# A graph attention layer with a routed feed-forward on one core: queries by two fp32r products, gathers indexed from the full table, late stages tile by tile

## The chip, the core and the metric

The kernel runs on one core of a Trainium2 chip. A core has five engines, each with its own instruction queue: PE (TensorE, matmuls and transposes), DVE (VectorE), ACT (ScalarE), POOL (GpSimd) and SP (SyncE, which here only issues DMAs). They meet at semaphores written out by hand in the kernel. The metric is the device time of one execution in microseconds, the median of several.

## What is computed

3125 nodes of 256 numbers (`D`), 8 heads of 32 (`DH`), and a fixed list of 53125 edges sorted by their target `dst`. Cut to what matters, on one device:

```
xn = layernorm(x)
qkv = xn @ W_qkv + b_qkv                              # per head q, k, v
scores = (k[src] * q[dst]).sum(-1) / sqrt(32)         # per edge and head
ex = exp(scores - segment_max(scores, dst)[dst])
message = segment_sum(v[src] * (ex / denom[dst]), dst)
gnn = concat([xn, message]) @ W_out + b_out
mix = (q' @ (k'^T v' / N)) @ Wfc.T + bfc              # linear attention over all nodes, q', k', v' from xn
x1 = x + gnn + mix
h = layernorm(x1)
logits = h @ gate_w + gate_b;  probs = softmax(logits);  idx = argmax(probs)
pos = place of the node among those with its idx, in order;  kept = pos < C      # C = ceil(1.25 N / 8) = 489
buf[idx, pos] = h                                     # 8 experts x C rows
y = (relu(buf @ w1 + b1) @ w2 + b2)[idx, pos] * prob * kept
return x1 + nan_to_num(y)
```

An expert's hidden width is 1024.

## The kernel before

All of it is fp32 in and out. A value `a` is carried as a high part rounded to a shorter format (fp32r, or bf16) and a low part, the rest; a product is then `hi*hi + hi*lo + lo*hi`, three matmuls (the `products` helper, L1876).

Four stages run one after the other, with a barrier between them.

**`project_stage`** (0 to about 154 us) goes over 25 tiles of 128 nodes: layer norm, transposes, q, k and v. k and v go to a table in HBM, `kv_tab`. q stays in SBUF in three bf16 parts, `q3`, whose 768 bf16 per node share their place with the sums `acc` of later (`accq`). ACT writes the first part, DVE the rest `q_rest`, and POOL the other two parts.

**`edge_stage`** (155 to about 804 us) works on slots, 128 edges each, all of one tile of target nodes. A batch is 4 slots (`BS`), a chunk 4 batches (`BC`, 16 slots, `CH`), and there are 110 batches. What each engine does in a batch:

- POOL (L868): four gathers, each of 128 rows of k and v (128x512) by an indirect DMA into a ring, `kv`. The row numbers come from `index`, a copy that DVE makes per chunk out of the full table `src_step` (`stage`, L997), for which POOL waits at the start of each chunk.
- DVE: `one_hot` (`hotT`, bf16, 128x512, L1005), the product `prod` = k * q (L1088), its sums per head `scores` (L1096), and `weighted` = v * probs (L1024), these three over 1024 numbers per partition; once per chunk the running maximum over the edges of a node (`fwd`, L1041, and others).
- PE: `expand` (L1151) makes each edge's q, `ps_q`, as the product of the one-hot with q's parts: 4 slots x 3 parts. `turn_hot` (L1197) turns the one-hot, `add_up` (L1202, L1206) adds `weighted` up by node, and the scores are turned to rows and back in each chunk (L1161, L1189).
- ACT: `take_hot` (L933) copies the turned one-hot to fp32, `take_sums` (L937) puts the probabilities beside the weighted v, and `flush` (L943) copies finished sums to `acc`.

`over` runs the batches with the first and last of them written out and a loop between, in the order `body` gives on each engine. In batches 0 to 4 `mixes` adds the products of mix's small weight matrices.

**`sublayer_stage`** goes over 25 tiles: POOL makes the message (sum over denominator, L1390), PE turns it (L1402) and ACT and DVE split it, PE does three groups of products into `ps_o` (L1414 from the normed x, L1417 bias, L1426 message), DVE adds the residual x1 and takes its statistics (`bn_stats`).

**`expert_stage`**, when all tiles are done: mean and variance, one `pow` on POOL in two pieces (L1583), h normalised, 26 tiles turned on PE (L1837) for the gate's products (L1849), logits (L1704), softmax and choice on DVE and ACT for all tiles at once, counts of nodes per expert by a product with a triangle of ones, the row of each node `to_row` (L1755), and then POOL's 25 scatters of h's rows to `x_buf` in HBM (L1607). Then eight experts. SP loads the expert's rows back, PE turns them (L1864), ACT and DVE split them (L1650, L1763). In the hidden part, eight columns of 128 (`FT`), PE makes 12 products a column into `ps_h`, ACT makes `hid` and `hid_hi` (L1659, L1661), DVE `hid_lo` (L1780). In the output part, four quarters of 128 rows (`CT`), PE makes 24 products a quarter into `ps_y`, DVE adds the bias (`y_sum`, L1797), ACT scales by the probability (`y_w`, L1680), DVE cleans it of NaN and infinities (`y_neg`, `y_fin`, `yb`, L1803 to L1814), and POOL adds the rows into the output (L1620). ACT also makes the high parts of the weights: w1's (L1627) ahead of the next expert, and w2's two halves (L1631) between the hidden columns of the expert that uses them, since `w2_hi` has one buffer.

## Time and profile before

| | before |
|---|---|
| median of 3 runs | 1182.94 us (1181.19 to 1189.39) |
| the profiled execution | 1183.58 us, span 1181.8 us |
| mean granted TensorE clock | 0.908 of full |
| PE busy | 974.0 us (82%), 5857 instructions |
| DVE busy | 778.7 us (66%), 1479 |
| POOL busy | 618.7 us (52%), 639 |
| ACT busy | 460.2 us (39%), 1146 |
| gathers (`kv`, L868) | 440, 465.4 us busy |
| `expand` (`ps_q`, L1151) | 1320 products |
| `add_up` (`ps_acc`, L1202) | 880 products |
| an expert's products (L1876) | 192 |

Busy times are those of the profiled execution, and shares are shares of its span. The median stands for the kernel's time; the spans and starts of all rows below belong to the profiled execution, whose own time is 0.64 us above the median. A busy engine is not yet the one that sets the pace; that is read stage by stage.

### The profile page before, as it was taken

What the parts mean: (1) busy time and instruction counts of PE and PEld (TensorE: products, weight loads), DVE (VectorE), ACT (ScalarE), POOL (GpSimd) and SP (SyncE); (2) the same over time, 40 slices, a digit from 0 to 9 for tenths busy, and PEclk for the clock granted to TensorE, in tenths of its full rate; (3) what the DMA queues carried; (4) which work ended last, traced back from release to release, by engine and by line L of the source; (5) the groups of instructions that cost most, each with busy time, mean ns of one, the idle gap of its engine ahead of it and who ended that gap; (6) DMA issues with size and microseconds to landing.
All of it is one profiled execution on the core that took longest, in us unless ns stands there. A gap on an engine that the chain in (4) does not pass through costs nothing. (4 is left out here: it accounts for less than half of the span.)

```text
span 1181.8 us, 22987 instructions
## 1 busy us (share of the span) xinstructions
PE 974.0 (82%) x5857; PEld 736.4 (62%) x5857; DVE 778.7 (66%) x1479; ACT 460.2 (39%) x1146; POOL 618.7 (52%) x639
## 2 busy tenths in 40 slices
PE   3988757988988988988988988988988049999996
PEld 2766535665665665665665665656878038888885
DVE  4526336888888888888888888752452217777775
ACT  1312202444444444444444444452112026665563
POOL 4522356777777777777777777601230522222232
PEclk9998978999999999999999999886985559999998
DMA  6452676777777667677677777503332213454430
GB/s 217 154 109 105 206 249 197 206 211 229 213 221 223 199 204 233 203 219 222 206 215 224 211 212 225 166 1 108 108 100 100 92 51 99 114 141 130 107 77 2
DMA packets 90855, 192.36 MB, mean 163 GB/s; under 512 B 18100, under 2 KB 46393, under 8 KB 90750
## 3 DMA queue, kind: packets, MB, share of 16 engines
q0 software_dynamic: 41200, 120.02, 35.8%
q1 hardware_dynamic: 47268, 68.63, 18.3%
q10 hardware_dynamic: 2282, 2.37, 0.6%
q8 instruction: 57, 0.93, 0.3%
q14 instruction: 48, 0.39, 0.1%
HBM read 166.08 MB, written 28.66 MB: 165 GB/s over the span
## 5 line engine op out<-in xcount | busy, mean ns | idle before, releaser
L868 POOL DMA_INDIRECT kv<-kv_tab,index x440 | 465.4, 1058 | 154.1 <-issue 132.9
L1202 PE MATMUL ps_acc<-weighted,hot 128*128 128x264 f32 x880 | 296.1, 444 | 9.1 <-ACT weighted L937 2.3
L943 ACT ACTIVATE accq<-ps_acc x441 | 172.4, 391 | 321.2 <-PE ps_acc L1206 228.1
L1151 PE MATMUL ps_q<-accq,hotT 128*128 x1320 | 192.7, 289 | 67.0 <-issue 20.5
L1151 PEld LDWEIGHTS ps_q<-accq,hotT 128*128 128x128 bf16 x1320 | 126.8, 99 | 114.9 <-issue 75.8
L1202 PEld LDWEIGHTS ps_acc<-weighted,hot 128*128 128x128 f32 x880 | 139.5, 199 | 56.9 <-issue 35.8
L1088 DVE TENSOR_TENSOR prod<-kv,ps_q 128x1024 f32<-128x1024 f32 x110 | 133.9, 1217 | 43.3 <-issue 25.6
L1620 POOL DMA_INDIRECT out_dram<-yb,token x32 | 51.1, 1596 | 170.3 <-DVE yb L1814 170.3
L1024 DVE TENSOR_TENSOR weighted<-kv,probs 128x1024 f32<-128x1024 f32 x110 | 133.9, 1217 | 8.3 <-PE ps_acc L1206 5.2
L1096 DVE TENSOR_REDUCE scores<-prod 128x32 f32<-128x1024 f32 x110 | 133.2, 1211 | 2.9
L1206 PE MATMUL ps_acc<-ident 128*128 128x2 bf16 x440 | 74.5, 169 | 1.2 <-ACT accq L943 0.7
L1876 PE MATMUL ps_y<-w_hi,hid_hi 128*128 128x256 f32 x256 | 73.3, 286 | 0.3 <-DVE w_lo L1774 0.3
L1876 PE MATMUL ps_y<-w_hi,hid_lo 128*128 128x256 f32 x256 | 72.5, 283 | 0.0
L1876 PE MATMUL ps_y<-w_lo,hid_hi 128*128 128x256 f32 x256 | 72.2, 282 | 0.0
L1206 PEld LDWEIGHTS ps_acc<-ident 128*128 128x128 bf16 x440 | 44.0, 100 | 44.5 <-issue 29.2
L707 PE MATMUL ps_qkv<-w_part,xnT_now 128*128 128x384 f32 x300 | 69.4, 368 | 0.0
L1780 DVE TENSOR_TENSOR hid_lo<-hid,hid_hi 128x512 fp32r<-128x512 f32 x64 | 43.5, 689 | 36.8 <-ACT hid_hi L1661 36.6
L933 ACT ACTIVATE hot<-ps_hot 128x512 f32<-128x512 bf16 x110 | 65.3, 594 | 1.5 <-PE ps_hot L1197 0.7
L1876 PE MATMUL ps_h<-xbT_hi,w_hi 128*128 128x490 f32 x128 | 53.9, 421 | 13.6 <-ACT hid_hi L1661 11.1
L1390 POOL TENSOR_TENSOR msg<-accq,rden 128x256 f32<-128x256 f32 x25 | 16.4, 661 | 86.9 <-PE ps_T L1402 44.4
L707 PEld LDWEIGHTS ps_qkv<-w_part,xnT_now 128*128 128x128 f32 x300 | 53.5, 200 | 4.6 <-issue 4.6
L1876 PE MATMUL ps_h<-xbT_hi,w_lo 128*128 128x490 f32 x128 | 50.4, 394 | 0.0
(295 smaller groups left out, 1585.1 us busy)
## 6 DMA issues: line engine op xcount, KB each, us to landing
w_raw<-in_L_ffn_w_dram SPq DMA_DIRECT2D x16, 1024.0 KB, 5.3
rel_wide<-rel_rows SPq DMA_DIRECT2D x28, 512.0 KB, 5.8
kv<-kv_tab,index POOLq DMA_INDIRECT x440, 4.1
xnT_rows<-xnT_now SPq DMA_DIRECT2D x25, 256.0 KB, 2.3
kv_tab<-kv SPq DMA_DIRECT2D x25, 256.0 KB, 2.0
xT<-xnT_rows SPq DMA_DIRECT2D x25, 256.0 KB, 2.7
x_buf<-kv SPq DMA_DIRECT2D x8, 520.0 KB, 7.9
xb<-x_buf SPq DMA_DIRECT2D x8, 520.0 KB, 4.9
```

The lines of the kernel that those rows point to most:

```text
L707: pe.matmul(ps_qkv[:, n % 2, a, 0:W3], xnT_now[:, n % 3, x_part * KD + k, :], w_parts[w_part][:, k, a * W3:(a + 1) * W3], start=(x_part + ...
L868: pool.indirect_dma_start(kv[:, BS * g % RING + m, :], None, kv_tab, bass.IndirectOffsetOnAxis(ap=index[:, g // BC % 2, column:column + 1] ...
L933: act.activation(hot[:, g % 2, :], turned_hot, ACT.Copy).then_inc(hot_ready, 1)
L943: act.activation(t["acc"][:, tile, :], ps_acc[:, bank, 0:W], ACT.Copy).then_inc(flushed, 1)
L1024: dve.tensor_tensor(weighted[:, g % 2, :, :].rearrange("p s (h c) -> p s h c", c=DH + 1)[:, :, :, 0:DH], values(ring(g)), probs[:, g // BC ...
L1088: dve.tensor_tensor(by_head(prod[:, :, :]), keys(ring(g)), by_head(ps_q[:, :, :]), ALU.mult)\
L1096: dve.tensor_reduce(scores[:, g // BC % 2, g % BC * BS * H:(g % BC + 1) * BS * H] .rearrange("p (s h) -> p s h", h=H), by_head(prod[:, :, ...
L1151: last = pe.matmul(ps_q[:, m, :], hotT[:, g % BODY, m * P:(m + 1) * P], t["q3"][:, bass.ds((steps[m] >> 4) + part * D, D)], start=(part == ...
L1202: pe.matmul(ps_acc[:, bass.ds(bank, 1), 0:W], hot[:, (at.first - SUM) % 2, m * P:(m + 1) * P], weighted[:, (at.first - SUM) % 2, m, :], st ...
L1206: pe.matmul(ps_acc[:, bass.ds(fresh, 1), W:W + 2], t["ident16"][:, :], t["ident16"][:, 0:2], start=True, stop=True, skip_group_check=True) ...
L1620: pool.indirect_dma_start(out, bass.IndirectOffsetOnAxis(ap=token[:, j, q:q + 1], axis=0), yb[:, j, q, :], None, bounds_check=N - 1, oob_i ...
L1876: last = pe.matmul(out_ps, a, b, start=(n == 0), stop=(n == len(passes) - 1))
```

## The change

Three things are changed together.

**q in two fp32r parts.** `q2` holds two fp32r parts of q per node in place of three bf16 ones. ACT writes the first and DVE the rest, and POOL's two operations per tile in `project_stage` go. The sums `acc` get a place of their own, `xacc`. Both sides of the product are fp32r now: ACT copies each batch's one-hot to `hotR`, a batch ahead. `expand` then makes 4 x 2 products a batch.

**Gathers indexed from the full table.** POOL takes its row numbers straight from `src_step`; `index`, DVE's `stage` and POOL's wait for it go.

**Late stages by tiles.** The two late stages become one, `late_stage`. During the last three batches of edges, PE and ACT multiply the gate into the weights (`gate_turns`, `gate_products`, `gate_of_bias`), so that the tile products give the raw gate values in 8 or 16 further columns of `ps_o`; the 26 turned tiles and gate products go. From these, from each tile's mean and 1/std, and from the statistics, DVE gets the logits. Routing runs in five groups of five tiles: logits two tiles after a group's last, choice three after, rows five after; ACT normalises h tile by tile, and POOL scatters tiles of earlier groups between the messages. x is loaded again by tiles. In the experts, which are now written out in place of a loop, w2's high part gets two buffers and its two copies move behind the first two quarters of the expert before; the cleaning of a quarter comes after the next quarter's bias (`add_bias`, `clean`), and the last quarter's after the next expert's first hidden column.

The core of the diff:

```diff
@@ expand, on PE
-                        for part in range(3):
-                            last = pe.matmul(ps_q[:, m, :], hotT[:, g % BODY, m * P:(m + 1) * P],
-                                             t["q3"][:, bass.ds((steps[m] >> 4) + part * D, D)],
-                                             start=(part == 0), stop=(part == 2))
+                        for part in range(2):
+                            last = pe.matmul(ps_q[:, m, :], hotR[:, g % 2, m * P:(m + 1) * P],
+                                             t["q2"][:, bass.ds((steps[m] >> 4) + part * D, D)],
+                                             start=(part == 0), stop=(part == 1))
@@ the batch on ACT
+                def copy_one_hot(g):
+                    act.wait_ge(hotT_ready, g + 1)
+                    if g >= 2:
+                        act.wait_ge(q_ready, g - 1)
+                    act.activation(hotR[:, g % 2, :], hotT[:, g % BODY, :], ACT.Copy).then_inc(hotR_ready, 1)
...
+                    if first + 1 < BATCHES:
+                        copy_one_hot(first + 1)
@@ the gathers, on POOL
-                    if g % BC == 0:
-                        pool.wait_ge(staged, at.chunk(1, 1))
-                        pool.sem_inc(issued, 1)
...
-                                                    ap=index[:, g // BC % 2, column:column + 1], axis=0))\
+                                                    ap=t["src_step"][:, column:column + 1], axis=0))\
@@ the last batches, on PE
+                def gate_turns():
+                    pe.wait_ge(prod_done, BATCHES)
+                    for k in range(KD):
+                        for row, w in ((k, t["mix_rhs"]), (KD + k, t["wo_msg"])):
+                            for j in range(KD):
+                                last = pe.transpose(ps_q[:, row, j * P:(j + 1) * P], w[:, j, k * P:(k + 1) * P],
+                                                    t["ident"][:, :])
...
@@ late_stage on POOL
+                for n in range(2, NB):
+                    message(n)
+                    g = group_that_ended(n, 3)
+                    if g is not None:
+                        roots(g)
+                    allowed = max((b for a, b in GROUPS if b + 8 <= n), default=0)
+                    if sent < allowed:
+                        scatter(sent)
...
@@ late_stage on DVE
+                for n in range(NB):
+                    if n + 1 < NB:
+                        lower(n + 1)
+                    take_out(n)
+                    if n:
+                        statistics(n - 1)
+                    if n >= 2:
+                        aggregate(n - 2)
...
+                    for phase, later in ((to_logits, 2), (to_choice, 3), (to_rows, 5)):
+                        g = group_that_ended(n, later)
+                        if g is not None:
+                            phase(g)
@@ an expert on ACT
+                    scale_y(e, 0)
+                    if e + 1 < X:
+                        act.wait_ge(w2_in, 16 * (e + 2))
+                    for q in range(1, CT):
+                        if e + 1 < X and q <= 2:
+                            high_w2(e + 1, q - 1)
+                        scale_y(e, q)
@@ an expert on DVE
+                        if f == 0 and e:
+                            clean(e - 1, CT - 1)
+                        if f in (3, 5):
+                            low_w2(e, f // 4)
...
+                    for q in range(CT):
+                        add_bias(e, q)
+                        if q:
+                            clean(e, q - 1)
```

`to_logits` is ten small operations on DVE over a group's 5 tiles x 8 experts, `to_choice` seven and an accompanying one, `to_rows` nine; `roots` on POOL is an add and a `pow` for 5 tiles. Each hands over to the next by a semaphore.

How the order moves, at three places. First ACT in the edge steps, at the start of a chunk; before:

```order
L933 ACTIVATE hot<-ps_hot 128x512
L937 ACTIVATE weighted<-probs 128x32
L917 ACTIVATE rise<-run_f,run_b 8x1
L919 ACTIVATE rises<-ident,rise 8x8
L943 REGISTER_ALU
L943 ISA
L943 REGISTER_ALU
L943 ACTIVATE accq<-ps_acc 128x264
```

The same place now:

```order
L945 ACTIVATE hot<-ps_hot 128x512
L955 ACTIVATE weighted<-probs 128x32
L951 ACTIVATE hotR<-hotT 128x512
L929 ACTIVATE rise<-run_f,run_b 8x1
L931 ACTIVATE rises<-ident,rise 8x8
L961 REGISTER_ALU
L961 ISA
L961 REGISTER_ALU
L961 ACTIVATE xacc<-ps_acc 128x264
```

The new copy `hotR` stands ahead of the batch's flushes (`xacc`, before `accq`).

Second POOL behind the gathers. Before, messages, norm and scatters stand apart:

```order
L1390 TENSOR_TENSOR msg<-accq,rden 128x256 x25
L1335 UNCONDITIONAL_BRANCH
L1576 UNCONDITIONAL_BRANCH
L1578 MEMSET minus_half 128x26
L1580 TENSOR_SCALAR var_eps<-mv 128x26
L1583 TENSOR_TENSOR rstd<-var_eps,minus_half 128x4
L1583 TENSOR_TENSOR rstd<-var_eps,minus_half 128x22
...
L1607 DMA x_buf<-h,to_row 4096x260 x25
```

Now, for the last tiles of the loop and behind it (the message's buffer bears the name of the one whose place it shares, `xb`):

```order
L1551 TENSOR_TENSOR xb<-xacc,rden 128x256
L1559 TENSOR_SCALAR var_eps<-mv 128x5
L1561 TENSOR_TENSOR rstd<-var_eps,minus_half 128x5
L1568 DMA x_buf<-h,to_row 4096x260
L1551 TENSOR_TENSOR xb<-xacc,rden 128x256
L1568 DMA x_buf<-h,to_row 4096x260
L1602 MEMSET hid 128x2x23
L1568 DMA x_buf<-h,to_row 4096x260 x3
L1607 MEMSET hid_hi 128x8x23
L1559 TENSOR_SCALAR var_eps<-mv 128x5
L1561 TENSOR_TENSOR rstd<-var_eps,minus_half 128x5
L1568 DMA x_buf<-h,to_row 4096x260 x10
```

Scatters (`x_buf`) moved among the messages; ten of the 25 stand behind the last group's root.

Third ACT in an expert. Before, between hidden columns, and after them:

```order
L1661 ACTIVATE hid_hi<-ps_h,b1T 128x489
L1631 ACTIVATE w_hi<-w_raw 128x1024
L1654 REGISTER_ALU
L1659 ISA
L1659 ACTIVATE hid<-ps_h,b1T 128x489
L1661 ACTIVATE hid_hi<-ps_h,b1T 128x489
L1631 ACTIVATE w_hi<-w_raw 128x1024
...
L1627 ACTIVATE w_hi<-w_raw 128x1024 x2
L1677 REGISTER_ALU
L1680 ACTIVATE y_w<-y_sum,xb 128x256
```

Now (`w_hi` is the name of w1's and w2's high parts alike):

```order
L1709 ACTIVATE hid<-ps_h,b1T 128x489
L1711 ACTIVATE hid_hi<-ps_h,b1T 128x489
L1693 ACTIVATE xbT_hi<-ps_T 128x512 x2
L1651 ACTIVATE w_hi<-w_raw 128x1024 x2
L1699 ACTIVATE y_w<-y_sum,xb 128x256
L1655 ACTIVATE w_hi<-w_raw 128x1024
L1699 ACTIVATE y_w<-y_sum,xb 128x256
L1655 ACTIVATE w_hi<-w_raw 128x1024
L1699 ACTIVATE y_w<-y_sum,xb 128x256 x2
L1709 ACTIVATE hid<-ps_h,b1T 128x489
```

The two copies of w2 left the hidden columns and stand between the scalings of `y`.

## Rows read from the trace of the kernel before

**Rows 1.** Table by stretches: busy us (instructions) of each engine.
```profile
core 0: us, PE busy (x) PEld busy (x) DVE busy (x) ACT busy (x) POOL busy (x), PEclk, DMA share, GB/s
...
200.00:764.00 564.00, 499.52 (x3195) 346.81 (x3195) 468.74 (x738) 248.11 (x732) 434.07 (x408) 0.96 0.72 214
...
804.00:874.00 70.00, 65.50 (x400) 57.17 (x400) 30.96 (x78) 11.27 (x29) 16.44 (x25) 0.83 0.32 95
874.00:964.00 90.00, 35.38 (x167) 33.92 (x167) 23.09 (x93) 11.34 (x19) 31.99 (x39) 0.51 0.33 109
964.00:1171.00 207.00, 194.69 (x1206) 169.65 (x1207) 145.10 (x303) 125.77 (x203) 47.80 (x30) 0.98 0.37 96
```

**Rows 2.** Waits, 200 to 770 us: engine, what, releaser: us idle, times, longest.
```profile
POOL kv L868 <- issue: 123.8, 403, 1.3
...
DVE fwd L1041 <- PE ps_acc L1161: 46.8, 25, 3.2
...
POOL kv L868 <- DVE weighted L1024: 7.4, 5, 2.0
```

**Rows 3.** The line of the gathers: shortest/median/longest ns, from when to when.
```profile
L868 POOL DMA_INDIRECT kv<-kv_tab,index x440: 940/946/2236, 154.8 to 762.9; - x147
```

**Rows 4.** Timeline of PE, tile loop: start us, us, instruction [idle before <-releaser].
```profile
811.55 1.65 PE L1426 MATMUL ps_o<-wo_parts,msgT 128*128 128x256 f32 x6 [0.51 <-DVE msgT L1360]
...
815.47 1.63 PE L1426 MATMUL ps_o<-wo_parts,msgT 128*128 128x256 f32 x6
...
866.23 0.96 PE L1426 MATMUL ps_o<-wo_parts,msgT 128*128 128x256 f32 x6
...
868.44 0.96 PE L1426 MATMUL ps_o<-wo_parts,msgT 128*128 128x256 f32 x6
...
872.66 0.97 PE L1426 MATMUL ps_o<-wo_parts,msgT 128*128 128x256 f32 x6
```

**Rows 5.** Timelines of POOL, DVE and PE from the norm to the first expert.
```profile
878.96 3.84 POOL L1583 TENSOR_TENSOR rstd<-var_eps,minus_half 128x22 f32<-128x22 f32 x1
...
912.20 0.38 DVE L1704 TENSOR_TENSOR logits<-ps_s,gate_bias 128x208 f32<-128x208 f32 x1 [22.08 <-PE ps_s L1849]
...
920.69 0.18 DVE L1747 TENSOR_SCALAR kept<-pos 128x26 f32<-128x26 f32 x1
...
922.21 0.18 DVE L1755 CAST to_row<-row_f 128x26 int32<-128x26 f32 x1
...
923.38 1.49 POOL L1607 DMA_INDIRECT x_buf<-h,to_row  x1 [38.60 <-DVEq L1756]
...
954.56 0.97 POOL L1607 DMA_INDIRECT x_buf<-h,to_row  x1 [0.30 <-issue]
...
964.49 0.77 PE L1876 MATMUL ps_h<-xbT_hi,w_hi 128*128 128x490 f32 x1 [2.09 <-DVE xbT_lo L1763]
```

**Rows 6.** Timelines of PE and ACT: two experts' hidden columns.
```profile
1047.27 0.49 PE L1876 MATMUL ps_h<-xbT_hi,w_hi 128*128 128x490 f32 x1 [0.70 <-ACT hid_hi L1661]
...
1048.20 1.07 ACT L1631 ACTIVATE w_hi<-w_raw 128x1024 fp32r<-128x1024 f32 x1
...
1073.01 0.49 PE L1876 MATMUL ps_h<-xbT_hi,w_hi 128*128 128x490 f32 x1 [0.89 <-ACT hid_hi L1661]
```

**Rows 7.** Timelines of PE and ACT: products and a one-hot copy.
```profile
404.47 0.60 ACT L933 ACTIVATE hot<-ps_hot 128x512 f32<-128x512 bf16 x1
...
421.13 1.79 PE L1151 MATMUL ps_q<-accq,hotT 128*128 x12
...
1043.01 0.28 PE L1876 MATMUL ps_y<-w_hi,hid_hi 128*128 128x256 f32 x1
...
1043.73 0.39 PE L1876 MATMUL ps_h<-xbT_hi,w_hi 128*128 128x490 f32 x1
...
1046.19 0.38 PE L1876 MATMUL ps_h<-xbT_hi,w_lo 128*128 128x490 f32 x1
```

**Rows 8.** Timelines of DVE and POOL: one multiply, one gather.
```profile
411.63 1.21 DVE L1024 TENSOR_TENSOR weighted<-kv,probs 128x1024 f32<-128x1024 f32 x1
...
411.83 1.83 POOL L868 DMA_INDIRECT kv<-kv_tab,index  x1 [0.30 <-issue]
```

More of the change, by code:

```diff
@@ L1126, in body @@
                                 .then_inc(mix_masked, 1)
-                for chunk in range(2):
-                    stage(chunk, CH * chunk)
                 for first in range(2):
@@ L1431, in expert_stage @@
[L1431 to L1454 removed]
+        x1, acc = t["x1"], t["acc"]
@@ new lines, in _ @@
+                pool.memset(hid[:, :, CAP:CAP_ROWS], 0.0).then_inc(pad_zero, 1)
+                while sent < GROUPS[-2][0]:
+                    scatter(sent)
+                    sent += 1
+                pool.wait_ge(out_done, NB)
+                pool.memset(hid_hi[:, :, CAP:CAP_ROWS].bitcast(F32), 0.0).then_inc(pad_zero, 1)
+                for g, (a, b) in enumerate(GROUPS):
+                    if b + 3 >= NB:
+                        roots(g)
+                while sent < NB:
+                    scatter(sent)
+                    sent += 1
@@ new lines, in statistics, with aggregate, wide, lanes @@
+                def statistics(n):
+                    dve.wait_ge(in_x1, n + 1)
+                    dve.bn_stats(stats[:, n, :], x1[:, n, :]).then_inc(ln2, 1)
+                def aggregate(n):
+                    dve.wait_ge(ln2, n + 1)
+                    dve.bn_aggr(mv[:, n, :], stats[:, n, :]).then_inc(aggregated, 1)
+                def wide(a, tiles):
+                    return a.unsqueeze(2).to_broadcast([P, tiles.stop - tiles.start, X])
+                def lanes(a, tiles):
+                    return a.unsqueeze(1).to_broadcast([P, tiles.stop - tiles.start, X])
@@ L1761, in split_rows @@
+                statistics(NB - 1)
+                for n in range(NB - 2, NB):
+                    aggregate(n)
+                for g, (a, b) in enumerate(GROUPS):
+                    for phase, later in ((to_logits, 2), (to_choice, 3), (to_rows, 5)):
+                        if b + later >= NB:
+                            phase(g)
+                def split_rows(e):
                     for k in range(KD):
-                        dve.wait_ge(xbT_hi_ready, done + k + 1)
+                        dve.wait_ge(xbT_hi_ready, e * KD + k + 1)
```

1016 lines of the change are left out of this document (536 added, 480 removed).

## The prediction, made before the changed kernel ran

> **What bounds the kernel now.** I read the table by stretches first [rows 1]. The reader is to see four stretches and, in each, which engine has no room. From 200 to 764 us (edge steps) POOL is busy 434 us, and between its gathers it has 123.8 us of "issue" gaps [rows 2]: together 558 of 564 us. PE is busy 500, DVE 469, ACT 248. So gathers set the pace. A gather takes 0.946 us in the median [rows 3] plus a gap of 123.8 / 403 = 0.31, so 1.25 us. The mean of 408 is 434.07 / 408 = 1.064 us: some are drawn out, 408 x (1.064 - 0.946) = 48 us in all. POOL waited for DVE (`weighted`) only 7.4 us. DVE is second: it waits 46.8 us for PE's turned scores [rows 2], and has few waits else.
>
> Then the last batches drain. From 804 to 874 PE is busy 65.5 of 70 us: 25 tiles at 2.21 us each once the clock is full (866.23 to 868.44), and 3.92 us at the half clock (811.55 to 815.47) [rows 4]; the mean granted clock is 0.83 of 2.4 GHz, so about a third of the stretch ran at 1.2. From 874 to 964 nothing is full: PE 35, DVE 23, POOL 32 of 90 us. It is a chain: norm, 26 transposed tiles and gate products, one routing over all tiles, 25 scatters at (954.56 - 923.38) / 24 = 1.30 us, load, first expert product at 964.49 [rows 5]. From 964 to 1171 PE is busy 195 of 207 us, and one expert takes 25.74 us (1047.27 to 1073.01) [rows 6].
>
> **Edge steps.** The q products go from 12 bf16 to 8 fp32r per batch. Before, twelve took 1.79 us at the outside, so at most 0.15 us each. An fp32r product of 256 columns starts 0.12 us after the one before it (six from 1043.01 to 1043.73) [rows 7]. Eight cost 8 x 0.12 = 0.96 to 8 x 0.15 = 1.2 us; I take 1.1, near bf16's pace, as each still needs its register step. PE gains about 0.6 us per batch, 66 us over 110 batches. Nearly all of it is beside POOL's gathers, and is worth nothing there. ACT gets a new copy of the one-hot (128x512) per batch; the like of it, `hot` from PSUM, takes 0.60 us [rows 7]. ACT has 564 - 248 = 316 us free for about 102 x 0.6 = 61. What is queued behind it on ACT are the flushes of sums, for which PE waits. It stands ahead of flush 0 of a batch, while ACT waits for PE anyway, and PE needs its result a batch of `add_up`s later: cost 0 to 0.1 us a batch, all under POOL. The dropped `index` copy and its wait free DVE by 0.17 us in a chunk of four batches, nothing on the path. What can be won is POOL's 7.4 us of waiting for DVE: DVE's wait for turned scores shrinks with the shorter product ahead of them. I take -6, bounds -8 and 0 apart from the first rival.
>
> **Drain, 764 to 804.** Three batches now carry eight transposes, a 128x1024 copy from PSUM, some dozen tiny gate products, and six small copies. PE and ACT wait for one another here, so they count: 8 x 0.25 + 1.2, then 12 x 0.2 + 5 x 0.25, then about 1, less what fits in waits; the 0.2 to 0.25 for one with its hand-over is the small operation's 0.22 [rows 5], the 1.2 the wide copy's 1.07 and its hand-over [rows 6]. I take +6, bounds +2 and +9.
>
> **Tile loop.** x is read again by tiles (128 KB beside 256 KB per tile); DMA share was 0.32 there [rows 1], so this hides. Products get 8 or 16 columns more; fixed at 0.13 us a product, they cost about nothing at the full clock and 0.13 us a tile at the half. DVE had 30.96 / 25 = 1.24 us per tile. It gets a small copy and a `bn_aggr` (0.25 together), and per group of five tiles 27 small operations. Such an operation took 0.38 us on 128x208, and 0.22 on 128x26 with its wait (eight from 920.69 to 922.21) [rows 5]; on 128x40 I take 0.22, since 40 is near 26. That is 27 x 0.22 / 5 = 1.2 us, so DVE needs 2.7 us per tile where PE needs 2.21. Over the 18 tiles that carry group work this is at most 18 x 0.5 = 9; some of it fits under PE's lead of a tile, and the operations without a wait are cheaper. I take +5. The start is later by 1 (the message now waits behind another split), the half-clock tiles give 1. Together +7, bounds +3 and +18. POOL in this loop: five messages (16.44 / 25 = 0.66), five scatters at 1.3 and a `pow` per group (3.84 / 22 x 5 = 0.9, with its add 1.3) make 11.1 us per group, 2.2 per tile: just under.
>
> **From the last tile to the first expert.** Before: last product of tile 24 ends at about 873.6, first expert product 964.49: 90.9 us. After, from that end: last statistics 1.8; rows of group 3, nine operations, 2.0; logits of group 4, ten, 2.2; exponential 0.8; choice, seven, 1.5; count on PE 0.7 (0.5 at the half clock twice over, with the hand-over); rows of group 4, 2.0. That is 11.0. POOL's scatters 15 to 19 go at about +4 and hide; 20 to 24 start at +11, and the last at 11 + 4 x 1.3 = 16.2. From the last scatter's start to the first expert product it is 964.49 - 954.56 = 9.9, unchanged. 26 us, so -65. Bounds: small operations at 0.18 and at 0.30 give 24 and 30; if the scatters of the loop slip behind, ten follow routing, 33. Weight splits for the first expert (four copies of 1.07 on ACT behind ten for `h`) end by +16 and hide.
>
> **Experts.** In an expert's 25.74 us, 96 products at 0.12 are 11.5, eight transposes 0.8 (at their 0.1 each, an estimate from the 0.12), and the rest, 13.4 us, are 48 wide products. The stall among them is ACT: it does the two `w_hi` copies of w2 (1.07 us, one at 1048.20) between the hidden columns, and PE waits for `hid_hi` [rows 6]. These copies move into the second half of an expert, where ACT is mostly idle, and w2's high part gets a second buffer. Also `y_sum` of the last quarter no longer stands behind the cleaning. Without waits the wide products start 0.224 us apart (eleven steps from 1043.73 to 1046.19) [rows 7], so 48 are 10.7. ACT's 1.1 us plus hand-over against PE's 1.34 per column leaves about 0.8. So 11.5 in place of 13.4: -1.9 per expert, -14 for eight (bounds -5 and -19). The last expert's end: cleaning of quarter 3 behind that of quarter 2, +1.
>
> **Sum.** -6 + 6 + 7 - 65 - 14 + 1 = -71. The profiled execution took 1183.6 us with a span of 1181.8; the median of three runs is 1182.9, 0.6 less. 1183.6 - 71 = 1112.6; I say 1112.
>
> **Rivals.**
> (a) Gathers meet DVE otherwise. The gather at 411.83 took 1.83 us, and ended 0.8 after DVE's `weighted` (411.63 to 412.84) [rows 8]; that is 0.45 us per batch now. DVE will stand elsewhere against POOL. Between none and a whole 1.22 us per batch it is -48 to +85; half way either way is 1088 or 1150. For a large part: each change of DVE's waits shifts this. Against: POOL always meets one `weighted` in a batch whatever the phase, so the mean hardly moves. The Trainium skill, "SBUF — State Buffer" (section "SBUF: two separate sides"), says that a VectorE operation with two SBUF inputs and GpSimd take a shared port pair by turns, the loser waiting for the whole instruction. By that rule, the trace agrees, and the loss per batch stays while `weighted` stays.
> (b) The tile loop is DVE's and its lags add up, routing of groups late: +15 to +25, 1132.
> (c) Slower: the ACT copy falls in series with every batch: one-hot, copy, product, multiply. Price (0.60 + 0.2) x 110 = 88, so 1200. It decides from 0.65 us a batch. For it: ACT now stands between DVE's one-hot and PE's product in every batch. Against: the copy is made a batch ahead of its use.
> (d) More half clock in the edge steps, since PE is busy 0.6 us less of 5.5. Clock there is 0.96 [rows 1]. PE at the half clock lasts up to twice, and reaches DVE where PE waits were short; +10 to +20, 1127. The Trainium skill, "TensorE: Matmul & The Clock Gate" (section "What's actually happening"), says that the throttled state is the default and activity lifts it. That speaks against this change; rows 1 show 0.51 of full clock where PE was 35 us busy of 90.
> (e) The late chain is not shortened (a wait of POOL or ACT holds the groups back to the end): 1112 + 60 = 1172, about no change.
>
> **Chances.** Forecast, 1103 to 1123: 0.55. (a) 0.12, half each side. (b) 0.15. (c) 0.04. (d) 0.10. (e) 0.04. The range 1088 to 1138 leaves out (c), (e), and half of (a), with bits of (b): under 0.2. About 1% is what a measurement of this kernel tells from no change. Faster by over 1%: 0.93; within 1%: 0.03; slower: 0.04.
>
> **What would show it.** Gathers end near 757 to 763 us, and POOL's waits for DVE are gone; q products start about 0.13 us apart; the tile loop takes 72 to 80 us, with scatters among its messages; from its last product to the first expert product it is 24 to 30 us; experts stand 23.8 us apart. It is wrong if gathers come slower than 1.4 us apart, if the first expert starts after 930, or if PE still waits 2 us or more per expert for `hid_hi`.

## The result, and the profile after

The changed kernel takes 1139.11 us (median of 4 runs, 1135.15 to 1142.62), the kernel before in the same comparison 1182.07 (1175.99 to 1189.39). The ratio is 0.963, 95% interval 0.957 to 0.970. It is 43 us faster where 71 were forecast, and lies 1 us above the stated range. The profiled execution took 1140.96 us with a span of 1139.2, so the two traces differ by 42.6 us. That difference is what is to be explained. One execution of a kernel below, the slowest of the six of "three moves" (1126.23 us), counts as a slow run and does not enter its ratio.

The busy times of the page, to be read beside the table of before:

```profile
PE 948.6 (83%) x5303; PEld 736.7 (65%) x5303; DVE 778.6 (68%) x1554; ACT 542.7 (48%) x1304; POOL 592.6 (52%) x601
```

PE has 554 products fewer and is only 25 us less busy. The table by stretches shows why, cut here at the changed kernel's own stages (columns as in [rows 1]):

```profile
core 0: us, PE busy (x) PEld busy (x) DVE busy (x) ACT busy (x) POOL busy (x), PEclk, DMA share, GB/s
152.00:200.00 48.00, 33.14 (x106) 21.54 (x106) 16.31 (x28) 6.64 (x15) 25.63 (x27) 0.61 0.54 171
200.00:764.00 564.00, 481.42 (x2797) 358.81 (x2797) 465.54 (x715) 306.87 (x837) 435.44 (x409) 0.92 0.71 214
764.00:820.00 56.00, 45.06 (x229) 32.04 (x227) 24.99 (x43) 27.21 (x80) 6.18 (x9) 0.81 0.13 41
820.00:909.00 89.00, 82.08 (x407) 70.45 (x407) 52.21 (x225) 26.60 (x67) 38.30 (x58) 0.69 0.54 173
909.00:936.00 27.00, 3.03 (x15) 2.29 (x15) 10.89 (x47) 11.37 (x21) 12.18 (x13) 0.50 0.43 144
936.00:1128.00 192.00, 191.42 (x1208) 166.38 (x1207) 144.64 (x298) 127.29 (x201) 48.26 (x29) 0.99 0.38 104
```

The reader is to see three things. The granted clock is 0.69 in the tile loop (820 to 909), where it was 0.83 before [rows 1], and the loop is 89 us long. It is 0.61 up to 200 us. And from 936 us on PE is full: 191.4 of 192.

The span of each trace, cut at the same events (starts from the timelines of POOL and PE):

| stretch | before | after | difference | forecast |
|---|---|---|---|---|
| start to POOL's first gather | 154.8 | 152.7 | -2.1 | 0 |
| first gather to the first of batch 10 | 55.9 | 66.5 | +10.6 | in the -6 |
| batch 10 to batch 109 | 548.0 | 547.2 | -0.8 | in the -6 |
| batch 109 to the first tile product | 48.9 | 54.1 | +5.2 | +7 |
| tile loop, to the end of the last product | 66.0 | 88.9 | +22.9 | +6 |
| to the first expert product | 90.9 | 26.3 | -64.6 | -65 |
| experts, to PE's end | 206.9 | 192.1 | -14.8 | -14 |
| to the end of the span | 10.4 | 11.4 | +1.0 | +1 |

The forecast's term for the tile loop was +7 in all, of which 1 is the later start. The whole miss is 28 us (42.6 for 71). The tile loop is 17 above its +6, and the first ten batches of edges are 10.6 longer, where no loss was put. The -6 that did not come in the steady steps adds 5, and the other stretches give 4 back.

**The first batches.** PE's timeline of the q products, after:

```profile
158.08 2.06 PE L1163 MATMUL ps_q<-q,hotR 128*128 x8 [18.68 <-DVE run_b L1145]
...
165.74 2.07 PE L1163 MATMUL ps_q<-q,hotR 128*128 x8 [1.52 <-ACT hotR L951]
175.13 2.07 PE L1163 MATMUL ps_q<-q,hotR 128*128 x8 [1.31 <-ACT hotR L951]
184.37 2.07 PE L1163 MATMUL ps_q<-q,hotR 128*128 x8 [1.16 <-ACT hotR L951]
189.30 1.33 PE L1163 MATMUL ps_q<-q,hotR 128*128 x8 [1.32 <-ACT hotR L951]
```

Batches 1 to 4 each wait for ACT's new copy. Batch 4's products stood at 180.42 us before, and at 189.30 now. The row of before:

```profile
180.42 1.75 PE L1151 MATMUL ps_q<-accq,hotT 128*128 x12 [2.74 <-DVE prod L1088]
```

In these batches ACT's program has the copies of the weight mix (L901) first and the one-hot's copy behind them, and each mix copy waits for PE. So PE waits for ACT, which had waited for PE. The clock, before and after, in stretches of 10 us:

```profile
165.00:175.00 10.00, 9.97 (x51) 6.13 (x50) 5.33 (x7) 1.40 (x4) 7.79 (x8) 0.99 0.78 232
175.00:185.00 10.00, 7.03 (x42) 5.04 (x40) 3.63 (x8) 1.24 (x4) 7.58 (x8) 1.00 0.79 240
```

```profile
165.00:175.00 10.00, 8.07 (x20) 5.05 (x20) 2.70 (x3) 1.68 (x4) 7.56 (x9) 0.50 0.79 247
175.00:185.00 10.00, 8.71 (x23) 5.69 (x24) 3.19 (x5) 0.96 (x3) 5.87 (x7) 0.50 0.73 222
```

Before, PE was busy for 9.97 us of the first ten and was granted 2.4 GHz; once up, the clock stayed at 1.00 even through the wait of 2.74 us ahead of batch 4. After, PE stood still for 1.2 to 1.5 us ahead of each of the four batches, and its clock stayed at 1.2 GHz to about 187 us. The weight mix is late by that, and POOL waits for it at its seventh batch of gathers:

```profile
POOL kv L869 <- ACT out_bias L901: 14.1, 1, 14.1
```

That wait was 3.4 us before (the timelines show the gathers of batch 6 start at 188.3 then, at 196.8 now).

**The tile loop.** DVE, ACT, POOL and PE around the first group's logits, in order of time:

```profile
845.76 2.34 POOL L1551 TENSOR_TENSOR xb<-xacc,rden 128x256 f32<-128x256 f32 x4
846.59 0.44 PE L1935 MATMUL ps_T<-ident,xb 128*128 128x128 f32 x2
846.97 0.62 DVE L1776 TENSOR_TENSOR logits<-raw,std 128x40 f32<-128x40 f32 x1
847.62 0.54 DVE L1777 TENSOR_TENSOR shift<-gate_sum,mean_step 128x40 f32<-128x40 f32 x1
...
849.47 0.24 ACT L1639 ACTIVATE ex<-logits 128x40 f32<-128x40 f32 x1 [4.31 <-DVE logits L1786]
849.61 0.37 ACT L1633 ACTIVATE hid_lo<-ps_T 128x256 fp32r<-128x256 f32 x1
850.01 0.42 DVE L1736 TENSOR_TENSOR hid_lo<-ps_T,hid_lo 128x256 fp32r<-128x256 f32 x1 [0.57 <-ACT hid_lo L1633]
850.49 1.00 PE L1974 MATMUL ps_y<-hid_lo 128*128 128x264 f32 x6 [1.16 <-DVE hid_lo L1736]
852.54 0.18 PE L1946 MATMUL ps_s<-chosen,upper 128*128 128x40 bf16 x1 [1.05 <-issue]
```

ACT waits 4.31 us for DVE's ten logit operations in order to take the exponential (L1639). Behind that stands the copy of the turned message (L1633, here named `hid_lo` for the buffer it shares), whose input PE had turned at 846.59 and had ready at 847.0: it was held for 2.6 us. DVE's split (L1736) needs the copy, and PE's products (L1974) need the split. PE stands for 1.16 us, and 1.05 us soon after. Then the clock:

```profile
835.00:850.00 15.00, 14.33 (x100) 12.24 (x98) 9.05 (x35) 2.46 (x8) 5.61 (x9) 1.00 0.56 159
850.00:872.00 22.00, 20.16 (x88) 17.43 (x88) 13.50 (x61) 8.22 (x21) 9.33 (x13) 0.61 0.66 222
872.00:883.00 11.00, 8.41 (x58) 7.19 (x58) 8.90 (x40) 3.37 (x8) 3.61 (x5) 1.00 0.65 201
883.00:909.00 26.00, 25.18 (x104) 21.96 (x104) 14.87 (x69) 10.79 (x27) 13.88 (x18) 0.52 0.25 87
```

It falls to the lower level behind the stalls at 850 and 852, comes back near 870, falls again behind a stall near 883, and stays low to the loop's end. In between, a stall of 1.35 us at 873.06 (PE's wait for DVE's `chosen`) left it at 1.00. The stall near 883 is POOL's: PE waited there for a message that stood behind a scatter.

```profile
883.09 0.44 PE L1935 MATMUL ps_T<-ident,xb 128*128 128x128 f32 x2 [1.61 <-POOL xb L1551]
```

Behind it ACT had the exponential and the two operations of one tile's normalisation ahead of the message's copy (from 884.25 to 885.40). A tile takes 2.29 us at the full clock (835.31, 837.60) and 4.03 at the half (862.95, 866.98):

```profile
835.31 0.99 PE L1974 MATMUL ps_y<-hid_lo 128*128 128x264 f32 x6
...
837.60 0.99 PE L1974 MATMUL ps_y<-hid_lo 128*128 128x264 f32 x6
...
862.95 1.67 PE L1974 MATMUL ps_y<-hid_lo 128*128 128x264 f32 x6
...
866.98 1.67 PE L1974 MATMUL ps_y<-hid_lo 128*128 128x264 f32 x6
```

So 25 tiles at the full clock would be 57 us. The rest of the 89 is the lower clock, at 1.74 us a tile, and the stalls. An estimate from the mean clocks: the clock cost (1 - 0.69) x 89 = 28 us here, and (1 - 0.83) x 70 = 12 us before [rows 1]. Of the 22.9 us, then, some 16 are clock and 2 the wider tiles (2.29 for 2.21 [rows 4]), which leaves about 5 for the stalls.

### The profile page after: what moved, and what is told of

The parts are those of the page before. It is cut to its first block and busy times, and to the rows that moved or that the text cites. A ratio compares the mean times of both kernels' runs of the same rounds, so it can differ in the third digit from the quotient of the medians.

```text
span 1139.2 us, 21354 instructions
## 1 busy us (share of the span) xinstructions
PE 948.6 (83%) x5303; PEld 736.7 (65%) x5303; DVE 778.6 (68%) x1554; ACT 542.7 (48%) x1304; POOL 592.6 (52%) x601
## 5 line engine op out<-in xcount | busy, mean ns | idle before, releaser
L869 POOL DMA_INDIRECT kv<-kv_tab,src_step x440 | 466.7, 1061 | 238.8 <-issue 220.9
L1214 PE MATMUL ps_acc<-weighted,hot 128*128 128x264 f32 x880 | 306.7, 461 | 9.1 <-DVE ps_acc L1034 7.0
L961 ACT ACTIVATE xacc<-ps_acc x441 | 171.7, 389 | 190.1 <-PE ps_acc L1218 120.8
L1163 PE MATMUL ps_q<-q,hotR 128*128 x880 | 155.5, 324 | 87.7 <-DVE prod L1104 39.4
L1163 PEld LDWEIGHTS ps_q<-q,hotR 128*128 128x128 f32 x880 | 131.5, 209 | 98.5 <-issue 96.5
L1214 PEld LDWEIGHTS ps_acc<-weighted,hot 128*128 128x128 f32 x880 | 145.0, 207 | 55.9 <-issue 28.5
L951 ACT ACTIVATE hotR<-hotT 128x512 fp32r<-128x512 bf16 x110 | 69.1, 629 | 88.3 <-DVE hotT L1022 74.3
L702 PEld LDWEIGHTS ps_qkv<-w_part,xnT_now 128*128 128x128 f32 x300 | 54.1, 202 | 4.6 <-issue 4.6
L1709 ACT ACTIVATE hid<-ps_h,b1T 128x489 f32<-128x489 f32 x64 | 43.0, 672 | 19.1 <-PE ps_h L2003 16.2
```

Source lines behind the costliest of these rows:

```text
L702: pe.matmul(ps_qkv[:, n % 2, a, 0:W3], xnT_now[:, n % 3, x_part * KD + k, :], w_parts[w_part][:, k, a * W3:(a + 1) * W3], start=(x_part + ...
L869: pool.indirect_dma_start(kv[:, BS * g % RING + m, :], None, kv_tab, bass.IndirectOffsetOnAxis(ap=t["src_step"][:, column:column + 1], axi ...
L951: act.activation(hotR[:, g % 2, :], hotT[:, g % BODY, :], ACT.Copy).then_inc(hotR_ready, 1)
L961: act.activation(t["acc"][:, tile, :], ps_acc[:, bank, 0:W], ACT.Copy).then_inc(flushed, 1)
L1163: last = pe.matmul(ps_q[:, m, :], hotR[:, g % 2, m * P:(m + 1) * P], t["q2"][:, bass.ds((steps[m] >> 4) + part * D, D)], start=(part == 0) ...
L1214: pe.matmul(ps_acc[:, bass.ds(bank, 1), 0:W], hot[:, (at.first - SUM) % 2, m * P:(m + 1) * P], weighted[:, (at.first - SUM) % 2, m, :], st ...
```

## The experiments

All kernels are the changed one with one edit, unless said. "Start" is from the first gather to the first of batch 6, "steps" from batch 10 to batch 109, "loop" the tile loop, "tail" from there to the first expert product, all from the profiled execution; "us" is the median. The kernel before, run again beside each group of these kernels, had medians of 1185 to 1188 us in place of 1182, so medians of different groups compare to about 5 us.

| kernel | us | start | steps | loop | tail | experts |
|---|---|---|---|---|---|---|
| before | 1182.07 | 33.5 | 548.0 | 66.0 | 90.9 | 206.9 |
| after | 1139.11 | 44.1 | 547.2 | 88.9 | 26.3 | 192.1 |
| one-hot copy first | 1133.37 | 33.2 | 546.2 | 90.1 | 27.1 | 192.1 |
| exponential later | 1131.70 | 42.4 | 554.9 | 76.1 | 26.6 | 192.9 |
| three bf16 products | 1137.45 | 34.0 | 552.9 | 91.8 | 27.0 | 191.9 |
| one q product | 1136.77 | 42.9 | 543.7 | 86.4 | 27.2 | 191.8 |
| w2's copies back | 1147.54 | 42.6 | 543.9 | 90.5 | 26.2 | 201.0 |
| junk products | 1132.81 | 42.3 | 553.0 | 82.0 | 26.2 | 193.1 |
| three groups | 1130.20 | 43.8 | 547.7 | 73.7 | 33.5 | 192.0 |
| three moves | 1111.89 | 32.8 | 544.9 | 70.6 | 26.4 | 191.7 |
| three moves, three bf16 | 1115.08 | 35.5 | 547.8 | 70.7 | 26.5 | 191.9 |
| three moves, six messages | 1120.13 | 32.1 | 547.2 | 79.1 | 27.3 | 192.8 |
| three moves, scatter later | 1114.74 | 33.1 | 551.1 | 69.5 | 27.4 | 192.0 |

The steps differ by up to 11 us (543.9 to 554.9) among kernels whose steady edge code is the same, and the loop by up to 5 (86.4 to 91.8) among the five in which it is as in the changed kernel. So a difference of 5 us in a whole time says little, and the stretch that was edited has to be read.

**ACT copies the one-hot ahead of the mix copies.**

```diff
-                    if first in mixes and first < SUM:
-                        mixes[first]()
                     if first + 1 < BATCHES:
                         copy_one_hot(first + 1)
+                    if first in mixes and first < SUM:
+                        mixes[first]()
```

> The changed kernel with ACT's copy of the one-hot ahead of the five weight-mix copies of batches 0 to 4. In the changed kernel the first six q products start at 158.1, 165.7, 175.1, 184.4, 189.3 us and each waits 1.2 to 1.5 us for `hotR`; the granted clock is 0.50 from 155 to about 187 us, and POOL's seventh batch of gathers starts at 196.8 us (188.3 before). Theory A, the copy stands in series behind the mix copies, and the gaps this makes on PE keep the clock low: the waits go, the clock rises near 165 us, gathers of batch 6 start near 188, and the whole is 8 to 10 us shorter than the changed kernel (near 1130). Rival B, shorter q products alone leave PE too little work to raise the clock: only the four waits go, the clock stays at 0.50 to 187 us, 3 to 5 us shorter.

The seventh batch of gathers starts 33.2 us after the first (44.1 in the changed kernel, 33.5 before). The waits for `hotR` are gone from batch 1 on, and the clock rises where it did before:

```profile
165.00:175.00 10.00, 9.01 (x39) 5.69 (x38) 5.09 (x7) 2.55 (x6) 7.56 (x9) 0.84 0.73 213
175.00:185.00 10.00, 8.37 (x38) 5.85 (x38) 5.43 (x8) 2.19 (x5) 7.56 (x9) 0.93 0.80 260
```

Theory A: an order of two lines on ACT cost the 10.6 us. The median fell by 5.7 us, less than the 8 to 10 expected, and its ratio (0.952 to 0.965) overlaps the changed kernel's. The evidence is the stretch. In the profiled runs the whole fell by 8.6 us, though the first gather came 4 us later, in a stage that the edit doesn't touch.

**ACT takes the exponential one tile later.**

```diff
-                    g = group_that_ended(n, 2)
+                    g = group_that_ended(n, 3)
                     if g is not None:
                         exponentials(g)
```

> The changed kernel with ACT's exponential of a group of tiles one tile later, so that the copy of the turned message and not the exponential stands first behind DVE's logits. In the changed kernel the tile loop takes 88.9 us (first product 820.5, last ends 909.4), with the clock at 0.50 from about 852 to 870 and from 884 on. Theory A, ACT's queue (the copy waits for the exponential, that waits for DVE's ten operations) is what makes PE stall and lose the clock twice: PE's stalls for `hid_lo` of 1.2 us at each group shrink by 0.5 to 1.5, the clock holds, and the loop takes 70 to 75 us, the whole some 14 to 18 less. Rival B, DVE's group work alone is longer than PE's tile whatever ACT does: stalls of 0.6 us or more stay, the clock still falls, and the whole is at most 3 us shorter.

The loop falls from 88.9 to 76.1 us, near A's 70 to 75. PE's stall behind the first group's logits is 0.43 us (1.16 before the edit), and the mean clock in the loop is 0.85:

```profile
827.00:904.00 77.00, 69.00 (x407) 58.77 (x407) 52.38 (x225) 26.17 (x65) 37.23 (x57) 0.85 0.61 195
```

```profile
856.84 1.00 PE L1974 MATMUL ps_y<-hid_lo 128*128 128x264 f32 x6 [0.43 <-DVE hid_lo L1736]
```

No operation was taken away, and DVE is busy as long as before (52.4 us, 52.2 in the changed kernel), so DVE's work as such was not the limit of the loop; what stood behind it in ACT's queue was the larger part. PE does not stand still less in the loop as a whole (8.0 of 77 us here, 6.9 of 89 before the edit), as it waits longer for POOL's messages. What came back is the clock. The median fell by 7.4 and not by 12.8; in the profiled run the steps were 7.7 us longer.

**Queries by three bf16 products again.** `hotR` and its copy go, POOL splits q in the project stage, and `expand` is as it was:

```diff
-                        for part in range(2):
-                            last = pe.matmul(ps_q[:, m, :], hotR[:, g % 2, m * P:(m + 1) * P],
+                        for part in range(3):
+                            last = pe.matmul(ps_q[:, m, :], hotT[:, g % BODY, m * P:(m + 1) * P],
```

> The changed kernel with queries by three bf16 products again: no `hotR`, POOL splits q in the project stage, the rest (gathers from the full table, late stages by tiles) as changed. Theory A, q in two parts is worth nothing in the steady edge steps, since gathers set the pace, and costs some 8 us at their start: this kernel is 6 to 10 us faster than the changed one (near 1131), with the seventh batch of gathers near 188 us. Rival B, the start is slow for another cause (the longer program, the later end of the project stage): no difference. Rival C, the shorter products do pay somewhere in the 564 us: this one is 5 or more slower.

The start is 34.0 us (33.5 before the change), so the slow start belongs to the q part (A, not B). The whole is 1.7 us faster, less than A's 6 to 10; the steps were 552.9 in the profiled run, inside the spread of kernels with one edge code. This run alone could not say whether the shorter products pay in the steps.

**One q product.** The low part of q is left out.

```diff
-                        for part in range(2):
+                        for part in range(1):
```

> The changed kernel with the first of the two q products alone: the low part of q is left out, so scores are of rounded q. PE's work falls by a further four products a batch, about 0.5 us, 55 us in all. Theory A, gathers set the pace: nothing changes in the steady steps (gathers of batch 10 to 109 take 547 us as in the changed kernel, 1 us either way). Rival B, PE's work counts in some batches: 5 to 20 us less. Rival C, with less work PE falls to the low clock more often and stalls DVE, and the gathers get later: 3 to 15 us more.

Half of q's products go, and the steps take 543.7 us. That is 3.5 below the changed kernel, where theory A allowed 1, and level with the lowest of the kernels that keep both products (543.9). PE is busy 444.7 of 544 us there at a mean clock of 0.89. Read with the run before: from twelve bf16 products to four fp32r ones, the pace of the gathers moves by no more than the spread of 11 us. Rival B at its lower end cannot be excluded.

**w2's copies back between the hidden columns.**

```diff
+                        if f in (1, 2):
+                            if f == 1:
+                                act.wait_ge(w2_in, 16 * (e + 1))
+                            high_w2(e, f - 1)
...
-                        if e + 1 < X and q <= 2:
-                            high_w2(e + 1, q - 1)
```

> The changed kernel with ACT's two copies of w2's high part back between the second, third and fourth hidden columns of the expert that uses them; both buffers stay. In the changed kernel the experts take 192.1 us from the first hidden product to PE's last (206.9 before), with no wait for `hid_hi`. Theory A, the copies' place in ACT's queue is the gain: PE waits for `hid_hi` come back and the experts take 203 to 207 us, the whole 11 to 15 more than the changed kernel (near 1151). Rival B, the gain is from the later cleaning of y or from the loop's end: 192 to 196 us stay.

The experts take 201.0 us (192.1 after, 206.9 before), and PE's waits come back in part:

```profile
PE ps_h L2000 <- ACT hid_hi L1708: 7.4, 16, 0.5
```

In the kernel before, the same row of the waits reads:

```profile
PE ps_h L1876 <- ACT hid_hi L1661: 11.1, 23, 1.0
```

The stretch ends between the two theories (203 to 207, 192 to 196). So 8.9 of the 14.8 us are the place of these copies. The other 5.9 belong to what this kernel keeps (the later cleaning of y, the experts written out, the second buffer); which of them was not tried.

**Junk products where PE would stand still.** Nine products onto an unused bank ahead of the two waits at each group.

```diff
+                    if group_that_ended(n, 4) is not None:
+                        fill(9)
                     pe.wait_ge(low, n + 1)
...
+                        fill(9)
                         count(g)
```

> The changed kernel with nine junk products (128x256, some 1.1 us at the full clock) on PE ahead of its wait for the split message at the tile where the logits of a group stall it, and nine ahead of the count's wait: 72 or more further products in the tile loop, on an output that nothing reads. It does more work and takes no wait away. Theory A, the loop's length is the lost clock, and the clock falls because PE stands still there: the clock holds and the loop shortens from 88.9 to 70 to 76 us. Rival B, the clock falls for another cause and comes back by itself: the loop is as long or up to 9 us longer. Rival C, PE's own wait for DVE is most of the length: no change within 2.

With 72 products more, the loop is 6.9 us shorter (88.9 to 82.0), and its mean clock rises from 0.69 to 0.87:

```profile
824.00:906.00 82.00, 76.05 (x471) 66.38 (x472) 52.40 (x225) 26.83 (x67) 38.29 (x58) 0.87 0.58 187
```

The 82.0 lies below the 86.4 to 91.8 of the unedited loops. More work in less time, with no wait taken away: part of what the loop lost was the clock, and the clock followed PE's standing still. It holds at 1.00 from 837 to 865 us, through the first group's logits, where the changed kernel's fell:

```profile
837.00:865.00 28.00, 27.21 (x192) 23.61 (x190) 19.73 (x86) 7.56 (x20) 8.50 (x13) 1.00 0.58 183
865.00:874.00 9.00, 8.19 (x40) 7.71 (x41) 6.04 (x24) 3.61 (x9) 7.28 (x10) 0.62 0.94 317
```

It falls at 866 us, behind a stall of 1.57 us for a message of POOL's, ahead of which no junk stands. The gain is short of the expected 13 to 19, since such stalls stay and the junk takes up to 9 us itself.

**Three groups of tiles.**

```diff
-    GROUPS = [(a, min(a + 5, NB)) for a in range(0, NB, 5)]
+    GROUPS = [(0, 10), (10, 20), (20, NB)]
```

> The changed kernel with three groups of tiles (10, 10, 5) in place of five of 5: two episodes of DVE's small operations in the loop in place of four, each operation over twice the tiles. Theory A, each episode costs PE a stall and then a stretch of low clock: the loop shortens from 88.9 to 74 to 80 us, while the way from its end to the first expert grows from 26.3 to 29 to 33, since ten tiles' scatters follow the loop's last rows; 5 to 12 less in all. Rival B, one stall costs the clock for the rest of the loop whatever their number: 85 or more.

The loop is 73.7 us and the tail 33.5, each within a microsecond of what A gives (74 to 80, 29 to 33). The mean clock in the loop is 0.85, and the tail of scatters is longer: 8.9 us less in all. DVE's work in the loop fell too (41.7 us busy for 52.2), so this run does not part the one from the other.

**Three moves.** The first two edits, and PE's count and DVE's rows one tile later.

```diff
-                    g = group_that_ended(n, 4)
+                    g = group_that_ended(n, 5)
...
-                    for phase, later in ((to_logits, 2), (to_choice, 3), (to_rows, 5)):
+                    for phase, later in ((to_logits, 2), (to_choice, 3), (to_rows, 6)):
```

> Three moves together: ACT copies the one-hot ahead of the weight-mix copies (which brought the seventh batch of gathers from 44.1 to 33.2 us after the first), ACT takes the exponential a tile later (which brought the tile loop from 88.9 to 76.1 us), and PE counts, and DVE makes the rows, one tile later still, since what was left of PE's stalls was its wait for `chosen` (7.6 us in three, the last behind the loop). Theory A: the two gains add, start -10, loop 68 to 73, the whole near 1112 to 1118. Rival B, the clock is lost elsewhere in place of where it was saved: 1124 or more.

1111.89 us (1105.57 to 1126.23, 6 runs); the ratio to the kernel before is 0.936, interval 0.930 to 0.941, which does not touch the changed kernel's 0.957 to 0.970. The gains of the first two add: the start is 32.8 us (33.2 with the first alone). The loop is 70.6, 5.5 below the second alone; the third move was not tried by itself. From 822 us on, the loop runs at the full clock:

```profile
807.00:822.00 15.00, 14.24 (x62) 11.85 (x63) 5.49 (x22) 1.76 (x5) 5.87 (x16) 0.60 0.74 233
822.00:837.00 15.00, 14.52 (x102) 12.54 (x101) 10.12 (x41) 3.26 (x9) 5.63 (x9) 1.00 0.53 159
837.00:852.00 15.00, 13.10 (x93) 11.26 (x91) 13.11 (x61) 8.06 (x20) 7.17 (x9) 1.00 0.81 263
852.00:867.00 15.00, 13.14 (x96) 11.39 (x95) 13.06 (x59) 7.49 (x19) 10.99 (x15) 1.00 0.86 309
```

DVE has the same operations as in the changed kernel, and from 837 to 867 us PE and DVE are equally full, 13.1 of 15 us each. This kernel beats both and has the lowest median of those run, though two of its variants below lie within the scatter of the runs.

**Three moves, and three bf16 products.** The edit of "three bf16 products", made to the kernel of three moves.

> The kernel of three moves, but queries by three bf16 products (no `hotR`, POOL splits q in the project stage). It prices the q part once its bad start is gone. Theory A, the gathers set the pace of the steady steps: equal within 4 us (1108 to 1116). Rival B, the shorter products pay there after all: 1117 to 1130.

1115.08 us (ratio 0.941, interval 0.938 to 0.944) beside 0.936 (0.930 to 0.941). The intervals overlap. Once the order on ACT is mended, the q part is worth about 3 us by the medians, and it may be nothing: theory A.

**Three moves, with six message buffers and a later root.**

```diff
-    AHEAD, MSGS = 8, 3
+    AHEAD, MSGS = 8, 6
...
-                    g = group_that_ended(n, 3)
+                    g = group_that_ended(n, 4)
                     if g is not None:
                         roots(g)
```

> The kernel of three moves (111.9 over 1000 us, loop 70.6 us) with six buffers for POOL's messages in place of three, and POOL's root of a group one tile later, behind two more messages. In that kernel PE still waits 5.6 us in three for a message (up to 1.9), each behind POOL's `pow`. Theory A, these are the last stalls of the loop: they go, the loop takes 64 to 67 us, the whole 3 to 6 less (near 1107). Rival B, the root made later holds DVE's logits back (they wait for it), which stalls the split: 70 or more.

The length is B's, the cause is neither's: PE still waits for messages, 5.8 us in four, and only 1.5 us in three for the split. The loop is 79.1 us. Its stalls are as long as those of the kernel of three moves (1.88, 1.73 and 1.75 us for 1.90, 1.86 and 1.86), but here the clock falls twice, the first time behind the one at 852.46:

```profile
852.00:864.00 12.00, 11.13 (x50) 9.72 (x50) 7.03 (x28) 4.11 (x10) 8.49 (x11) 0.57 0.91 297
```

Why the same stall costs the clock in one run and not in the other stays open. The trace of the kernel of three moves shows what both had missed. POOL's queue has a scatter between the root and the message, and the scatter waits:

```profile
843.54 1.20 POOL L1561 TENSOR_TENSOR rstd<-var_eps,minus_half 128x5 f32<-128x5 f32 x1
845.69 1.12 POOL L1568 DMA_INDIRECT x_buf<-h,to_row  x1 [0.94 <-ACT h L1648]
846.85 0.63 POOL L1551 TENSOR_TENSOR xb<-xacc,rden 128x256 f32<-128x256 f32 x1
```

**Three moves, with scatters one message later.**

```diff
-                    allowed = max((b for a, b in GROUPS if b + 8 <= n), default=0)
+                    allowed = max((b for a, b in GROUPS if b + 9 <= n), default=0)
```

> The kernel of three moves, three message buffers and the root in its old place, and POOL's scatters of a group one message later. In the kernel of three moves PE waits 1.9 us at three places for a message that stands behind a root, then behind a scatter that itself waits 0.9 us for the normalised tile and then takes 1.1. Theory A, the scatter's wait is what holds the message: those waits fall to 0.8 or less, the loop goes from 70.6 to 66 to 68 us, the whole 2 to 4 us less. Rival B, the root's 1.5 us of work alone makes PE wait 1.5 or more each time: no change in the loop.

The waits fall from 1.9 us at three places to 1.1 at two:

```profile
867.72 0.44 PE L1935 MATMUL ps_T<-ident,xb 128*128 128x128 f32 x2 [1.12 <-POOL xb L1551]
881.01 0.44 PE L1935 MATMUL ps_T<-ident,xb 128*128 128x128 f32 x2 [1.10 <-POOL xb L1551]
```

The scatter was part of it, as theory A says, but the loop gained only 1.1 us (69.5) where 66 to 68 was expected, and the median, 1114.74, does not differ from 1111.89 by more than the runs scatter.

## Why the prediction missed

**What held.** From the last tile to the first expert 26 us were forecast and 26.3 came. Its pieces held too: logits, choice and rows of the last group took 2.1, 1.4 and 2.0 us (for 2.2, 1.5, 2.0). Experts in the middle stand 23.8 us apart (960.83, 984.61 and 1008.37), as forecast (24.1 in the mean of all, with the first at 25.1). They take 14.8 less in eight where 14 was the term, though the working's own 1.9 for each of eight is 15.2. The size held better than its cause: the working laid it to ACT's two copies, and their place accounts for 8.9 of the 14.8. The end is +1.0 for +1, and the drain with the loop's start +5.2 for +7. The steady edge steps did not move (-0.8), which fits a pace set by the gathers: they start 1.25 us apart in the median and 1.38 in the mean, before and after.

**The tile loop, +7 forecast, +22.9 measured (and the 1 of its start apart).** The step that failed reads: "Over the 18 tiles that carry group work this is at most 18 x 0.5 = 9". It spread DVE's group work evenly over the tiles and charged what exceeds PE's time. The work comes in a lump of ten operations, and the lump was costed on DVE alone. ACT's queue behind it was not followed: the exponential waits for the lump, and the copy on which PE's next products hang stands behind the exponential. Nor did any term price what a stall of a microsecond does to the clock. Of the 22.9 us about 5 are the stalls themselves and some 16 the lower clock, 1.74 us a tile. Moving the exponential gave 12.8 us back, junk products alone gave 6.9. Part of the clock was lost behind a message of POOL's that stood behind a root and a scatter; the working took POOL's five messages, five scatters and `pow` as a sum (11.1 us a group, "just under") and not in their order. Rival (b) names the stretch and the size (+15 to +25), and its mechanism, DVE's lags, is part of it. Its working has no clock.

The same part says that the wider products "cost about nothing at the full clock". A tile takes 2.29 us in place of 2.21 [rows 4]: 2 us over 25 tiles.

**The first batches, +10.6 where the term was -6.** The step that failed reads: "It stands ahead of flush 0 of a batch, while ACT waits for PE anyway". That is true of the steady body. In batches 0 to 4 ACT has the mix copies ahead of it, and the order shown ahead of the prediction was of a steady batch only. Rival (c) had the mechanism, the copy in series with PE's product, but priced it for all batches or none; it holds in four. Rival (d) had the other half, a lower clock in the edge steps when PE has less to do, and there the mean is 0.92 for 0.96. Yet in the steady steps the gathers kept their pace; the lower clock cost time only where PE is waited for. The Trainium skill, "TensorE: Matmul & The Clock Gate" (section "What's actually happening"), says that the throttled state is the default and activity lifts it. By that rule, the trace agrees: PE stayed at 0.50 through 165 to 185 us with the waits in it, and was at 0.84 to 0.93 there once they were gone.

**The q products themselves** take 1.19 us for eight where 1.1 was forecast. The twelve of before take 1.48 at the full clock where nothing is in their way; the 1.79 us of [rows 7] was not their shortest. So PE gained 0.3 us a batch in place of 0.6. As the gathers kept their pace, that changed nothing in the sum.

```profile
205.69 1.19 PE L1163 MATMUL ps_q<-q,hotR 128*128 x8
```

**The -6 in the steady steps** was the waits of POOL for DVE, 7.4 us. They fell to 3.8, and the time did not follow by as much as could be told. With a spread of 11 us between executions of one edge code, a term of 6 could be neither seen nor missed.

The kernel of three moves takes 1111.9 us, and the forecast was 1112. That is luck in part: it is another kernel than the one forecast, with three orders changed. In its profiled execution (span 1107.4) the drain, the loop's start and the loop cost 7 us where 13 were forecast, and the steps gave 3.

## What to carry to other kernels

When work comes in lumps between a pipeline's regular steps, follow every queue that waits for the lump, not only the engine that does it: what stands behind the waiting instruction is what the pipeline pays for. Look at the first and last batches of a loop in the order as well as at a steady one. And where PE is the bound, a stall of one or two microseconds can cost several more in lower clock (17 us at 1.2 GHz behind the first pair here, 25 behind the second stall), and may cost nothing: read the granted clock behind each stall before costing it at its own length.

## What was not expected of the hardware

- Two stalls of PE, 1.16 and 1.05 us, the second 2 us behind the first, were followed by about 17 us at 1.2 GHz (to about 870), and one of 1.61 us alone by 25 us, to the loop's end. In the kernel of three moves, stalls of up to 1.9 us left the clock at 1.00, and in the kernel with six messages one of 1.88 us did not. What decides it stays open.
- Some of DVE's small operations on 128x40 took 0.54 to 0.63 us in place of 0.20 while POOL was at work on its messages or scatters (the two at 846.97 and 847.62 took 0.62 and 0.54 beside POOL's 845.76 to 848.10).
- The same edge code took 543.9 to 554.9 us from batch 10 to 109 in the profiled executions. What decides it stays open.
